# Layer 1 of a fused decoder: the value product behind the queries, the output projection in two passes

### What does this kernel compute?

```python
x = layernorm(x + attn(x))           # 32 query heads, 8 key/value heads of 128, causal, ALiBi-like bias
x = layernorm(x + xattn(x, ctx))     # queries from x, keys and values from ctx and x, RMS norm
x = layernorm(x + ffn(x))            # gated, quantised-tile weights with a LoRA part

def attn(h):                         # layer 1
    q, k, v = split(h @ w_qkv)
    p = softmax(q @ k.T * scale + bias)
    return (p @ v) @ w_o
```

### What was edited?

In layer 1 TensorE makes the value product after the queries (and after the turned keys of the first steps), no longer before them. ScalarE takes the high outputs after the exponentials, no longer before them, and VectorE the low outputs after the low queries, no longer before the reciprocal sums. The last four steps of layer 1 keep the old places on ScalarE and VectorE. In both layers the output projection does all eight matmuls with the outputs' high part first, waiting only for that part, and then four with the low part. The number of matmuls, the banks and the buffers are as before.

```diff
 def project_out(a, g, b):
-                pe.wait_ge(dve_o[a], s - 1)
                 need(pe, dve_y[a], s - 2)
+                pe.wait_ge(act_o[a], s - 1)
                 for n, h in enumerate(O_ORDER):
...
-                    for i, (l, r) in enumerate(parts(OH[:, par, tok], OL[:, par, tok], woH[:, h], woL[:, h])):
-                        mm = pe.matmul(ps[:, B_Y, :], l, r, start=n == 0 and i == 0, stop=n == HPG - 1 and i == 2)
+                    for i, r in enumerate((woH[:, h], woL[:, h])):
+                        pe.matmul(ps[:, B_Y, :], OH[:, par, tok], r, start=n == 0 and i == 0, stop=False)
+                pe.wait_ge(dve_o[a], s - 1)
+                for n, h in enumerate(O_ORDER):
+                    tok = slice(h * S, (h + 1) * S)
+                    mm = pe.matmul(ps[:, B_Y, :], OL[:, par, tok], woH[:, h], start=False, stop=n == HPG - 1)
                     if b == 1 and n == 1:
                         mm.then_inc(o_part, 1)
 def first(g, b):            # TensorE
-                if live(g, b, -2):
-                    weigh_values(0, s - 2, b - 2)
                 if q_live(0, g, b):
                     project_q(g, b)
                 if live(g, b, 1) and key_by_pe(s + 1):
                     turn_keys(g, b)
+                if live(g, b, -2):
+                    weigh_values(0, s - 2, b - 2)
 def first(g, b):            # ScalarE
-                if live(g, b, -2):
+                if peeled(g) and s in NORM_TURN[0] and live(g, b, -2):
                     high_outputs(0, s - 2, b - 2)
...
                     x.then_inc(act_exp[0], 1)
+                if live(g, b, -2) and not (peeled(g) and s in NORM_TURN[0]):
+                    high_outputs(0, s - 2, b - 2)
 def first(g, b):            # VectorE
-                if live(g, b, -2) and not (peeled(g) and s == EARLY_O):
+                if live(g, b, -2) and peeled(g) and s in NORM_TURN[0] and s != EARLY_O:
                     low_outputs(0, s - 2, b - 2)
...
+                if live(g, b, -2) and not (peeled(g) and s in NORM_TURN[0]):
+                    low_outputs(0, s - 2, b - 2)
                 if live(g, b, 1):
                     dve.wait_ge(act_k[0], s + 2)
```

### What does the profiler show before the change?

The page is one execution under the profiler, slowest core; times in us unless marked ns, Lnnn a source line. Parts: engine busy times, 40 slices in busy tenths (PEclk is TensorE's granted clock), DMA queues, the critical chain, the costliest instruction groups (busy, mean ns, idle before and its releaser), DMA issues.

```text
span 1392.8 us, 25897 instructions
## 1 busy us (share of the span) xinstructions
PE 1362.9 (98%) x7799; PEld 1196.5 (86%) x7799; DVE 1061.4 (76%) x1954; ACT 848.4 (61%) x2886; POOL 595.0 (43%) x945
## 2 busy tenths in 40 slices
PE   8999999999999998989999999999999999999998
PEld 7788888888888887878888888888888888888887
DVE  5777777878787878777777687786777777878888
ACT  4546464646464555566667676676766767667643
POOL 1222222323222327564344454554544445545965
PEclk9999999999999999999999999999999999999999
DMA  7353535343434454565776667676766676667101
GB/s 242 92 145 92 144 93 149 98 136 105 128 106 128 108 159 113 149 180 162 204 200 195 182 196 201 194 189 192 205 188 185 197 204 197 182 198 202 70 16 46
DMA packets 162951, 214.94 MB, mean 154 GB/s; under 512 B 18352, under 2 KB 115376, under 8 KB 162480
## 3 DMA queue, kind: packets, MB, share of 16 engines
q1 hardware_dynamic: 162864, 214.02, 54.2%
HBM read 133.73 MB, written 80.22 MB: 154 GB/s over the span
## 4 chain that ended last, share of the span: by engine, by line
PE 51%; issue 25%; POOL 11%; DVE 6%; DMA 3%; ACT 2%; SPq 1%; POOLq 0%; DVEq 0%; ACTq 0%
PE ps L563 12%; PE ps L638 12%; PE ps L524 11%; PE ps L623 6%; PE ps L597 6%; POOL pr L1511 5%; POOL pr L1509 2%; POOL wqL L1492 1%; DMA turned_p<-pT 1%; PE ps L541 1%; ACT pr L896 1%; PE ps L690 1%; DMA PT<-turned_p 1%; POOL acc L1518 1%; POOL woL L1492 1%
## 5 line engine op out<-in xcount | busy, mean ns | idle before, releaser
L1509 POOL TENSOR_TENSOR pr<-pr,rsum 128x128 f32<-128x128 f32 (+1 forms) x128 | 65.4, 511 | 667.9 <-DVE rsum L1223 667.9
L896 ACT ACTIVATE pr<-ps,nbias,qsc 128x256 f32<-128x256 f32 x256 | 141.3, 562 | 110.6 <-DVE nbias L1357 110.3
L638 PE MATMUL ps<-woH,OH 128*128 128x512 f32 x512 | 200.9, 392 | 1.1 <-DVE OL L1114 0.6
L638 PE MATMUL ps<-woL,OH 128*128 128x512 f32 x512 | 200.0, 391 | 0.0
L638 PE MATMUL ps<-woH,OL 128*128 128x512 f32 x512 | 199.2, 389 | 0.0
L1511 POOL TENSOR_SCALAR pr<-pr,rsum 128x128 f32<-128x128 f32 (+1 forms) x384 | 171.9, 464 | 0.0
L814 ACT ACTIVATE OH<-ps 128x512 fp32r<-128x512 f32 x128 | 76.8, 600 | 152.2 <-PE ps L623 152.2
L563 PE MATMUL ps<-wkH,xH 128*128 128x256 f32 x512 | 145.6, 284 | 1.1 <-DVE VL L1114 1.1
L563 PE MATMUL ps<-wkH,xL 128*128 128x256 f32 x512 | 144.8, 283 | 0.0
L563 PE MATMUL ps<-wkL,xH 128*128 128x256 f32 x512 | 144.8, 283 | 0.0
L970 ACT ACTIVATE pr<-sc_b,nmax 128x128 f32<-128x128 f32 x256 | 99.8, 391 | 66.1 <-DVE nmax L1305 66.0
(11 more groups left out here) (173 smaller groups left out, 4203.1 us busy)
## 6 DMA issues: line engine op xcount, KB each, us to landing
turned_p<-pT SPq DMA_DIRECT2D x244, 128.0 KB, 2.4
PT<-turned_p SPq DMA_DIRECT2D x61, 512.0 KB, 3.7
turned_qk<-qkT SPq DMA_DIRECT2D x256, 96.0 KB, 2.1
QKt<-turned_qk SPq DMA_DIRECT2D x64, 384.0 KB, 3.7
turned_p<-pT SPq DMA_DIRECT2D x256, 80.0 KB, 1.9
PT<-turned_p SPq DMA_DIRECT2D x64, 320.0 KB, 2.9
rawq<-in_wq SPq DMA_DIRECT2D x64, 256.0 KB, 3.4
rawko<-in_wo SPq DMA_DIRECT2D x64, 256.0 KB, 4.0
```

The source lines that it names most:

```text
L638: mm = pe.matmul(ps[:, B_Y, :], l, r, start=n == 0 and i == 0, stop=n == HPG - 1 and i == 2)
L896: x = act.activation(pr[:, h, :].rearrange("p (j k r) -> p k j r", j=2, k=4), keys, ACT.Exp, bias=nbias[:, h:h + 1], scale=qsc[:, b % 2, h ...
L1509: pool.tensor_tensor(pr[:, 0, 0:n], pr[:, 0, 0:n], rsum[:, 0:1].to_broadcast([P, n]), ALU.mult)
```

### How long did it take before?

| What | Value |
| --- | --- |
| median of 3 runs | 1395.49 us (1394.72 to 1396.15) |
| the profiled execution's own time | 1394.6 us |
| its span in the trace | 1392.8 us |
| TensorE (PE) busy | 1362.9 us, 98% |
| weight loads (PEld) busy | 1196.5 us, 86% |
| VectorE (DVE) busy | 1061.4 us, 76% |
| ScalarE (ACT) busy | 848.4 us, 61% |
| GpSimd (POOL) busy | 595.0 us, 43% |
| mean granted TensorE clock | 0.994 of full |

### What was expected?

The prediction took TensorE to bound layer 1 at 8.53 us a step, with VectorE's lengthened chain overtaking it: about 1395.5 + 27 (chain) - 5 (value product's waits) + 3 (weight splits) = 1420 us, range 1402 to 1438 us.

### What happened to the run time?

Run time went up by 0.56%.

The changed kernel takes 1403.01 us (median of 5 runs, 1400.87 to 1405.60) against 1395.49 us before: ratio 1.0056, 95% interval 1.0040 to 1.0071. It is slower by about 7.5 us.

What follows compares the result with a forecast made beforehand.

Steps and rivals of the forecast that it cites:

- VectorE's closed chain: Layer 1: additions through exponentials, high and low queries to residual sum, 8.26 us a step against TensorE's 8.53 us.
- the chain grows from 8.26 to 9.00 us in every step: Layer 1, VectorE and ScalarE: 0.60 and 0.68 us of outputs enter, less waits of 0.37 and 0.17 us.
- the low outputs, moved behind the low queries: Layer 1, VectorE: the low outputs enter the chain with 0.68 us, having stood beside the exponentials before.
- some 58 steps pay 0.47 us each: Layer 1: steps in the new order exceed TensorE's step by 0.47 us each, about 27 us in all.
- The weight splits, which the prediction put at 3 us on top: VectorE: the weight splits take a little more time, 3 us in the sum.
- 5 us of the value product's waits: TensorE: the later value product may give back its 5.2 us of waits for the low probabilities.
- layer 2, with only the two passes: Layer 2: gets only the two passes and its low outputs are early, so no change in time.
- the prediction's other way: VectorE's run-ahead absorbs the shift, only value product waits go: about 1390 us; chance 0.1 of faster by over 0.2%.

### Why was the prediction wrong?

The main cause of the loss: the change puts the high outputs of a step on ScalarE between the exponentials and the high queries. There they lengthen by 0.48 us a closed chain: VectorE's additions of a step, ScalarE's exponentials and high queries, VectorE's low queries and the rest of its step up to the residual sum, behind which the next step's additions stand. In two of eight steps VectorE also splits a block of query weights, and there the chain had no slack left: it went from 8.52 to 9.00 us, over TensorE's 8.53 us a step. TensorE's output projection then waits for the late high outputs, and a group of eight steps went from 68.50 to 69.50 us. With the high outputs put back ahead of the exponentials and the value product ahead of the queries the kernel took 1393.18 us; with the value product alone put back 1401.75 us; with the high outputs left late but the two weight splits moved into VectorE's wait for the exponentials 1393.85 us; the kernel before, on that chip, 1394.40 us.

- **That layer 1 is bound by TensorE, with VectorE's closed chain close behind, and that the change lengthens this chain:** right. The chain of waits shows it: VectorE has 18% of it in the changed kernel, 6% in the kernel before, and 8% and 7% in the two varied kernels without the loss.
- **That the chain grows from 8.26 to 9.00 us in every step, 0.47 us over TensorE's:** this is the step that failed. The chain without weight split measured 8.40 us (from 7.92 us before, the 8.52 us less the split's 0.60 us), under TensorE's 8.53 us, so a plain step lost nothing. The terms were mis-sized by adding durations of instructions that overlap and by taking over one duration unchanged. The high outputs cost 0.48 us and not 0.60. The low outputs cost 0.60 us and not 0.68, and the end of the residual sum to the next start counted 0.09 us too much. The key split behind the low outputs became shorter, 0.20 us from its start to the next instruction in place of 0.41 us. The stretch from the turned probabilities to the residual sum lost another 0.08 us. Together 0.12 + 0.08 + 0.09 + 0.21 + 0.08 = 0.58 us of the 0.60 us.
- **That the low outputs, moved behind the low queries, lengthen the chain:** they do not. From the start of the low queries to that of the turned probabilities it was 1.39 us before and is 1.41 us after: the 0.37 us in which VectorE waited for GpSimd and the shorter key split paid for them. Kept in that place with the high outputs put back, they cost nothing measurable.
- **That some 58 steps pay 0.47 us each, 27 us in all:** the third to the seventh group lost 0.96 to 1.00 us each, and not 8 times 0.47 us. In the fifth group the step with the first weight split went from 8.85 to 9.00 us, the one with the second from 8.52 to 9.00 us, and the next, in which VectorE used to catch up, from 8.19 to 8.41 us; the sixth went from 8.98 to 9.12 us. The weight splits, which the prediction put at 3 us on top, decide where time is lost. An estimate from these steps shows why the slack of the plain ones doesn't pay for it: five steps of 8.40 us, two of 9.00 us and the sixth of 9.12 us make 69.12 us a group, over TensorE's 68.50 us, and with both splits in VectorE's wait seven of 8.40 us and one of 8.99 us make 67.79 us, under it. Counted from 0, the changed kernel's first additions stand 1.30 us behind at step 10, 6.95 us at step 55 and 9.25 us at step 63, the last of layer 1; 2.3 us of that came in the last group alone, and what made it so much there stays open. That is in the profiled execution, which took 1405.6 us and is the longest of the five; the medians differ by 7.5 us.
- **That 5 us of the value product's waits come back:** 2.2 us of them did (5.2 to 3.0 us). This is small beside the loss, and putting the value product back ahead of the queries alone moved the time by nothing measurable (1401.75 us).
- **That layer 2, with only the two passes, stays as it is:** the kernel with the two passes and the old places of value product and high outputs ran at 0.9993 of the time before (0.9983 to 1.0003), so the passes cost nothing measurable there or in layer 1.
- **That slack in VectorE's chain absorbs the shift, the prediction's other way, at 1390 us:** this held in the plain steps and failed in the two with a weight split. The 1403.01 us lie inside the predicted range of 1402 to 1438 us, but at its edge and by luck: the loss came from a few steps a group, and not from every step.

The Trainium skill, "Perfetto Trace Analysis", section "Identifying the Most-Contended Engine", takes the engine with the highest occupancy as the one to work on first, and judges TensorE's headroom by its FLOP rate or its weight loads. This trace agrees only in part: TensorE is the fullest, at 97% by matmuls and 85% by weight loads, but the chain of VectorE (75%) and ScalarE (60%), with its waits inside, set the pace of the steps that lost time.

### What carries over to other kernels?

Compare the closed chain of an engine that waits in its step with the pace of the engine that bounds, step by step and then over a whole group of steps, and not by the average share of busy time: a chain at 8.40 us against 8.53 us is free, and the same chain with 0.60 us more in two steps of eight is what costs. Work out such a chain from start to start, with the waits that a delay will absorb, as durations of neighbouring instructions overlap. Where a chain has a wait inside it, put periodic work such as weight splits into that wait before moving anything into the chain: here this took the kernel from 1.0056 of the time before to 0.9993 (0.9984 to 1.0003).

### What did the runs show of the hardware?

Instructions on one engine that do not wait for one another start before the one ahead has ended by the profile. On ScalarE in the changed kernel:

```profile
333.60 0.57 ACT L818 ACTIVATE OH<-ps 128x512 fp32r<-128x512 f32 x1
334.07 0.58 ACT L818 ACTIVATE QH<-ps 128x512 fp32r<-128x512 f32 x1
```

The high queries start 0.47 us behind the high outputs, which last 0.57 us: an overlap of 0.10 us. The Trainium skill, "ScalarE: Activation LUTs", section "What ACT_TABLE_LOAD costs", says that back-to-back ACTIVATEs overlap by about 93 ns; the trace agrees with its 0.10 us. On VectorE a sum of 128x512 elements that lasts 0.68 us is followed 0.60 us behind its start.

VectorE's key split (128x128) took 0.41 us in the kernel before, where it ran while GpSimd was normalising, and 0.28 us in the changed kernel, where it ran after GpSimd had ended. GpSimd's last instructions in a step of the kernel before, and in one of the changed kernel:

```profile
330.21 1.10 POOL L1511 TENSOR_SCALAR pr<-pr,rsum 128x128 f32<-128x128 f32 x3
```

```profile
334.36 1.06 POOL L1519 TENSOR_SCALAR pr<-pr,rsum 128x128 f32<-128x128 f32 x3
```

The key split started at 330.66 us, before the first of these ended at 331.31 us, and at 335.89 us, after the second had ended at 335.42 us. That GpSimd's work is what lengthened it was not tested by a run of its own.

The low probabilities show the same more sharply. On VectorE they take 0.67 us, but in the sixth step of a group, where GpSimd has already begun to split a block of query weights, 1.39 us:

```profile
354.04 1.29 POOL L1500 TENSOR_TENSOR wqL<-rawq,wqH 128x512 fp32r<-128x512 f32 x1 [1.21 <-ACT wqH L818]
354.49 1.39 DVE L1120 TENSOR_TENSOR PL<-PT,PH 128x512 fp32r<-128x512 f32 x1
```

They end 0.55 us behind GpSimd's end. In the step ahead VectorE began first: there the low probabilities kept their 0.67 us, and GpSimd's split took 1.67 in place of 1.29 us and ended 1.16 us behind them. So in these traces the instruction that starts second is the one that is lengthened. The 0.72 us more are what the sixth step has over a plain one, 9.12 us to 8.40 us; before the change the low probabilities took 1.67 us there, and the step 8.98 us.
